# GpSimd makes the scan's input of five of the 32 states in SBUF, from rows of B spread by DMA

## Chip, cores and metric

One Trainium2 chip, one program on all 8 cores; each core works on 2 of the 16 images and nothing passes between cores. The time is device microseconds of the slowest core, from launch to the last output. Engines: TensorE (PE in the rows, its weight loads PEld), VectorE (DVE), ScalarE (ACT), GpSimd (POOL), SyncE (SP), which issues all DMAs here.

## The reference, cut to what matters

Per image: 36 patch tokens, a class token and 77 text tokens make a sequence of 114 tokens of 192 channels. A two-directional selective scan (Mamba) block with a residual follows, then an attention block with three experts. The part around the change, for each direction (forward; backward with its own weights):

```python
def step(h, inp):                       # over the 114 tokens
    u_t, dt_t, B_t, C_t = inp           # u, dt: 384 channels; B, C: 16 states
    dA = jnp.exp(dt_t[..., None] * A)
    h = h * dA + dt_t[..., None] * B_t[:, None, :] * u_t[..., None]
    y = jnp.einsum('bdn,bn->bd', h, C_t)
    return (h, y)
```

## The kernel before, in words

A core holds its 2 x 114 = 228 tokens along the free axis (NT) and channels on the partitions: 384 channels are 3 blocks (DK) of 128, so one state of one direction is an instruction of 128 x 684. States are numbered S = 0 to 31: 0 to 15 forward, 16 to 31 backward. For each S:

- **TensorE** (spread_b) spreads row B[n] over the 128 partitions into PSUM (b_row, two slots), by a matmul of a selecting column with the bf16 parts of B; two states at a time, once VectorE has used up the pair before.
- **VectorE** (scan_input, L557) multiplies dtu = dt * u with it: bu(S), in PSUM, two slots.
- **ScalarE** (decay, L334) makes dA = exp(dt * A), three instructions per state, up to 8 states ahead.
- **VectorE** (scan, L570) runs h = dA * h + bu along the tokens: hs, in SBUF, four slots.
- **GpSimd** (L293) multiplies hs with row C[n], spread over the partitions in SBUF (cbc): hc, four slots. For the last two states VectorE does that itself (L597).
- **TensorE** (add) sums hc over the states in PSUM; it may use hc(S) when GpSimd has made it, and GpSimd may write hc(S) when the sum of S-4 is done.

Each engine runs its own list in the order written, and semaphores order them among each other. VectorE's list takes states in pairs: scan(S), scan(S+1), then scan_input(S+2), scan_input(S+3). In pairs 5 and 6 two steps of the backward softplus lie in between (L583, L588), and GpSimd has its counterparts behind hc of states 11 and 12 (L299, L303). Ahead of the scans GpSimd builds diagonal matrices (L251), and VectorE makes dt (L544) and dtu (L547).

Rows of C reach cbc by way of DRAM: once x_proj's result is in SBUF (rows), SP copies the 16 rows of C to c_rows and, when that has landed, issues two broadcasts to 128 partitions, states 0 and 1 first, then the other 14 (L211, L218); once per direction. Behind the scans come gating, output projection, the second layer norm and attention, mostly TensorE, with VectorE and ScalarE in short steps.

Of the kernel before, what the change touches and what calls it, by code (L numbers as in the profile page):

```python
# [14 lines left out]
ALU = mybir.AluOpType  # L15
# [4 lines left out]
NT = B * T  # L20
NPATCH, KP, KB = 36, 768, 6
CP, CK = 96, 2
DI, DK, NS, RANK = 384, 3, 16, 12
NX = 2 * NS + RANK
MID, LOW = 64, 96
NTD = DK * NT
STEPS = 2 * NS
# [5 lines left out]
NDA, NBU, NHS, NHC = 8, 2, 4, 4  # L33
# [18 lines left out]
Y_ORDER = (2, 0, 1)  # L52
CONV_POOL = 2
WARM = 8
SETS = "natural_log_exp_and_others"


def fusion_block(nc, pat_in, wtok_in, c96_in, txt_in, win_in, c128_in, wdt_in, wout_in, wqk_in, wvp_in, wg2_in,
                 qc_in, mask_in, back_in, out, c_rows):
    ctx = ExitStack()  # L60
    with ctx:
# [4 lines left out]
        wtok = sb("wtok", [128, KB, C])  # L66
# [35 lines left out]
        negA = sb("negA", [128, 2, DK, NS])  # L102
        diagD = sb("diagD", [128, 2 * DK, 128])
        diagC = sb("diagC", [128, DK * 4, 128])
# [12 lines left out]
        rows = sb("rows", [64, 2, NT])  # L117
# [6 lines left out]
        dtu = sb("dtu", [128, 2, DK, NT])  # L124
        dA = sb("dA", [128, 2, NDA, NTD])
        hs = sb("hs", [128, NHS, NTD])
# [13 lines left out]
        rscl = sb("rscl", [T, B, E])  # L140
        probT = sb("probT", [T, B, E, T])

        cenO, scaled, fin, rstdS, q0 = cenA, tap, hT, spe[:, 0, :], spr[0:HD, 0, :]

        ps = ctx.enter_context(nc.psum_tensor("ps", [128, 8, 512], F32))
# [7 lines left out]
        def bu(S):  # L153
            return line[:, (S % NBU) * 1024:(S % NBU) * 1024 + NTD]
# [24 lines left out]
        def taps_done(k, i):  # L179
# [3 lines left out]
        names = ("vo0 vo1 mask_bias rstdS masked sc1 lnA lnO conv00 conv01 ld_pat ld_wtok0 ld_wtok1 ld_96 "  # L183
                 "ld_txt ld_win ld_winz ld_128 ld_wdt ld_wout ld_tail const zero_col ones cen tap u warm sel "
                 "patch tok cenA sqA varA rstdA xnA inp xinc conv conv2 diagc0 diagc1 cv1 xcs xp rows0 rows1 "
                 "high0 mid0 low0 high1 mid1 low1 less0 less1 c_out c_in0 c_in1 c_in2 c_in3 negA0 negA diag "
                 "dtp xabs xexp xlog w w1 r dtv dtuv x1 spread bu dA hs hc hc_last ysum ysum_last skip zp zs "
                 "wvp wvo yg opc cenO sqO varO rstdO xnO qke g1e glp gm1 gm2 gex wmean woutc small vp q0 sc mx "
                 "pe_ pn ptp pte mix fin outd scaled proj cenh hc_two").split()
        s = {n: ctx.enter_context(nc.semaphore("s_" + n)) for n in names}  # L190
        block = ctx.enter_context(nc.Block())

        @block.sync
        def _(sp):
            half = KB // 2
            sp.dma_start(pat[:], pat_in).then_inc(s["ld_pat"], 16)
            for h in range(2):
                sp.dma_start(wtok[:, h * half:(h + 1) * half, :], wtok_in[:, h * half:(h + 1) * half, :])\
                  .then_inc(s["ld_wtok%d" % h], 16)
            sp.dma_start(c96[:], c96_in).then_inc(s["ld_96"], 16)  # L200
            sp.dma_start(hT[:].rearrange("p k (b t) -> p (k b) t", t=T)[:, :, NPATCH + 1:T], txt_in)\
              .then_inc(s["ld_txt"], 16)
            sp.dma_start(win[:, :, 0:DI], win_in[:, :, 0:DI]).then_inc(s["ld_win"], 16)
            sp.dma_start(c128[:], c128_in).then_inc(s["ld_128"], 16)
            sp.dma_start(wdt[2 * NS:NX + 1, :, :], wdt_in).then_inc(s["ld_wdt"], 16)
            sp.dma_start(wout[:], wout_in).then_inc(s["ld_wout"], 16)
            sp.dma_start(win[:, :, DI:2 * DI], win_in[:, :, DI:2 * DI]).then_inc(s["ld_winz"], 16)

            for d in range(2):
                sp.wait_ge(s["rows%d" % d], 1)  # L210
                sp.dma_start(c_rows[d], rows[NS:2 * NS, d, :]).then_inc(s["c_out"], 16)  # L211
                if d == 0:
                    for dst, src in ((wvp, wvp_in), (wqk, wqk_in), (qc, qc_in), (mask, mask_in), (back, back_in)):
                        sp.dma_start(dst[:], src).then_inc(s["ld_tail"], 16)
                    sp.dma_start(wg2[HD:CM, :], wg2_in).then_inc(s["ld_tail"], 16)
                sp.wait_ge(s["c_out"], 16 * (d + 1))
                for k, (n0, n1) in enumerate(((0, C_FIRST), (C_FIRST, NS))):
                    sp.dma_start(cbc[:, d, n0:n1, :],  # L218
                                 c_rows[d:d + 1, n0:n1, :].to_broadcast([128, n1 - n0, NT]))\
                      .then_inc(s["c_in%d" % (2 * d + k)], 16)  # L220
            for b in range(B):
                for m in range(CK):
                    sp.wait_ge(s["fin"], CK * b + m + 1)
                    sp.dma_start(out[:, m, b * T:(b + 1) * T], fin[:, m, b * T:(b + 1) * T]).then_inc(s["outd"], 16)
            sp.wait_ge(s["outd"], 16 * B * CK)
# [7 lines left out]
        def _(gp):  # L233
# [34 lines left out]
            x = xin[:, CONV_POOL, :]  # L268
# [18 lines left out]
            for S in range(LAST - 1):  # L287
                d, n = divmod(S, NS)
                gp.wait_ge(c_load(S), 16)
                gp.wait_ge(s["hs"], S + 1)  # L290
                if S >= NHC:
                    gp.wait_ge(s["ysum"], S - NHC + 1)
                gp.tensor_tensor(hc[:, S % NHC, :].rearrange("p (i n) -> p i n", i=DK),  # L293
                                 hs[:, S % NHS, :].rearrange("p (i n) -> p i n", i=DK),
                                 cbc[:, d, n:n + 1, :].to_broadcast([128, DK, NT]), ALU.mult).then_inc(s["hc"], 1)
                if S == POOL_AT["u"]:
                    gp.wait_ge(s["xlog"], DK + 1)
                    gp.wait_ge(s["w1"], DK + 1)
                    gp.tensor_tensor(flat(spl[:]), flat(spl[:]), flat(spw[:]), ALU.subtract).then_inc(s["u"], 1)  # L299
                if S == POOL_AT["dtu"]:  # L300
                    gp.wait_ge(s["dtv"], DK + 1)
                    gp.wait_ge(s["xcs"], 2 * DK)
                    gp.tensor_tensor(flat(dtu[:, 1, :, :]), flat(dt[:, 1, :, :]), flat(xc[:, 1, :, :]), ALU.mult)\  # L303
                      .then_inc(s["dtuv"], 1)
# [167 lines left out]
        def _(ve):  # L472
# [76 lines left out]
            def scan_input(S):  # L549
                d, n = divmod(S, NS)  # L550
                if n == 0:
                    ve.wait_ge(s["dtuv"], DK if d == 0 else DK + 1)
                if S % 2 == 0:
                    ve.wait_ge(s["spread"], S + 2)
                if S >= NBU:
                    ve.wait_ge(s["hs"], S - NBU + 1)
                ve.tensor_tensor(bu(S).rearrange("p (i n) -> p i n", i=DK), dtu[:, d, :, :],  # L557
                                 b_row(S).rearrange("p (o n) -> p o n", o=1).to_broadcast([128, DK, NT]), ALU.mult)\
                  .then_inc(s["bu"], 1)

            def scan(S):
                d, n = divmod(S, NS)
                ve.wait_ge(s["dA"], DK * (S + 1))
                ve.wait_ge(s["bu"], S + 1)
                if S >= NHS:
                    ve.wait_ge(s["hc"], S - NHS + 1)  # L566
                o, a, b_ = hs[:, S % NHS, :], dA[:, d, n % NDA, :], bu(S)
                if d:
                    o, a, b_ = o[:, ::-1], a[:, ::-1], b_[:, ::-1]
                ve.tensor_tensor_scan(o, a, b_, 0.0, op0=ALU.mult, op1=ALU.add).then_inc(s["hs"], 1)  # L570

            scan_input(0)
            for pair in range(STEPS // 2):
                S = 2 * pair
                scan(S)
                if S == 0:
                    scan_input(1)
                scan(S + 1)

                if pair == DVE_AT["r"]:  # L580
                    ve.wait_ge(s["xexp"], DK + 1)
                    ve.wait_ge(s["x1"], 2)
                    ve.scalar_tensor_tensor(flat(spr[:]), flat(dt[:, 1, :, :]), 0.0, flat(spe[:]), ALU.max, ALU.add)\  # L583
                      .then_inc(s["r"], 1)
                if pair == DVE_AT["dt"]:
                    ve.wait_ge(s["r"], DK + 1)
                    ve.wait_ge(s["u"], DK + 1)
                    ve.tensor_tensor(flat(dt[:, 1, :, :]), flat(spr[:]), flat(spl[:]), ALU.add).then_inc(s["dtv"], 1)  # L588
                if S + 2 < STEPS:
                    scan_input(S + 2)  # L590
                    scan_input(S + 3)

            ve.wait_ge(c_load(LAST), 16)
            ve.wait_ge(s["ysum"], LAST - NHC + 1)
# [133 lines left out]
        def _(pe):  # L728
# [49 lines left out]
            def spread_b(S):  # L778

                d, n = divmod(S, NS)  # L780
                if S >= 2 and S % 2 == 0:
                    pe.wait_ge(s["bu"], S)
                mm(b_row(S), sel[:, n:n + 1].to_broadcast([128, 128]), b_parts[:, d, :], True, True)\
                  .then_inc(s["spread"], 1)

# [24 lines left out]
            pe.wait_ge(s["warm"], 1)  # L810
            keep_warm(WARM, 3)

# [44 lines left out]
            def between(at):  # L857
# [13 lines left out]
                if at in PE_AT["centre"]:  # L871

                    m = PE_AT["centre"].index(at)
                    pe.wait_ge(s["wvo"], E)
                    if m:
                        pe.wait_ge(s["bu"], STEPS)
                    centre(hT, lambda m: bank(CEN[m], CM), "cenh", (m,), CM)
                if at in PE_AT["skip"]:

                    i = PE_AT["skip"].index(at)  # L880
# [5 lines left out]
                if at in PE_AT["wvp"]:  # L886

                    e = PE_AT["wvp"].index(at)
# [10 lines left out]
            for pair in range(STEPS // 2):  # L899
                S = 2 * pair  # L900
# [186 lines left out]
```

## Time and profile before

| | us |
|---|---|
| median of 3 runs | 135.82 (135.75 to 137.57) |
| span of the profiled execution, slowest core (core 6) | 134.0 |
| spans of the 8 cores in it | 129.4 to 134.0 |
| busy, of that span: TensorE | 104.2 (78%) |
| VectorE | 103.8 (77%) |
| GpSimd | 69.0 (51%) |
| ScalarE | 66.9 (50%) |

The span runs from the first to the last instruction of the core; what a run adds around it is in the median, which is 1.8 us above it. The rows are of core 6. A row of the timeline gives the start and the length of one instruction or of several alike in a row (x2), as recorded; a record can begin before the one in front of it ends. L followed by a number is the line in the listing above.

### The profile page before, as it was taken

The numbers are of one execution on the slowest core, as the hardware profiler recorded it, in microseconds if no ns is written. First come the engines' busy times: TensorE is split into PE (matmuls) and PEld (weight loads), VectorE is DVE, ScalarE is ACT, GpSimd is POOL, SyncE is SP. The second block draws the span as 40 slices with busy tenths as digits, with TensorE's granted clock in tenths as the row PEclk, the third lists the DMA queues.
The fourth block names the chain that finished last, engine by engine and source line by source line (L and its number), as shares of the span: only waits on it lengthen the run. The fifth ranks groups of instructions, "written<-read, shape, count | busy, mean of one in ns | idle before, by whom it ended". The sixth has DMA issues, their size and how long they took to land. (4 is left out here: it accounts for less than half of the span.)

```text
span 134.0 us, 1398 instructions; the slowest of 8 cores (129.4 to 134.0 us)
## 1 busy us (share of the span) xinstructions
PE 104.2 (78%) x420; PEld 72.3 (54%) x420; DVE 103.8 (77%) x153; ACT 66.9 (50%) x167; POOL 69.0 (51%) x64
## 2 busy tenths in 40 slices
PE   6799998996128886959376969998856585999993
PEld 2387868885026344526245635654444262686992
DVE  0011729529999999999999999999999998445951
ACT  3001180882999893999119605279950000274820
POOL 7004637007545866886979886688668730030000
PEclk9999999999965899999997797799999999999999
DMA  3995000066950189000000000000000000000002
GB/s 108 192 296 171 0 0 0 0 148 112 279 252 2 11 135 419 0 0 0 2 0 0 5 0 0 0 0 0 0 0 0 0 0 0 0 0 7 0 0 52
DMA packets 3381, 7.34 MB, mean 55 GB/s; under 512 B 1439, under 2 KB 2433, under 8 KB 3118
## 3 DMA queue, kind: packets, MB, share of 16 engines
q1 hardware_dynamic: 3374, 7.26, 19.9%
q8 instruction: 3, 0.05, 0.2%
q14 instruction: 4, 0.03, 0.1%
HBM read 7.05 MB, written 0.20 MB: 54 GB/s over the span
## 5 line engine op out<-in xcount | busy, mean ns | idle before, releaser
L293 POOL TENSOR_TENSOR hc<-hs,cbc 128x684 f32<-128x684 f32 x30 | 49.9, 1683 | 18.7 <-DVE hs L570 15.0
L570 DVE TENSOR_TENSOR_SCAN hs<-dA,ps 128x684 f32<-128x684 f32 x32 | 48.7, 1558 | 0.2
L730 PE MATMUL ps<-hc,c 128*128 128x228 f32 (+1 forms) x124 | 42.9, 490 | 1.5 <-DVE hc L604 1.5
L334 ACT ACTIVATE dA<-dt,negA 128x226 f32<-128x226 f32 x96 | 37.3, 472 | 8.5 <-DVE dt L588 5.7
L730 PEld LDWEIGHTS ps<-hc,c 128*128 128x128 f32 x124 | 24.5, 207 | 10.5 <-issue 7.0
L557 DVE TENSOR_TENSOR ps<-dtu,ps 128x684 f32<-128x684 f32 x32 | 26.1, 855 | 0.0
L730 PE MATMUL ps<-b_parts,sel 128*128 128x228 bf16 x32 | 6.3, 281 | 20.5 <-DVE ps L557 19.1
L730 PEld LDWEIGHTS ps<-b_parts,sel 128*128 128x128 bf16 x32 | 2.1, 101 | 30.9 <-DVE ps L557 25.7
L428 ACT ACTIVATE sq<-cenA 96x228 f32<-96x228 f32 x2 | 0.8, 393 | 17.3 <-DVE cenA L614 17.3
L251 POOL TENSOR_TENSOR diagC<-c 128x512 f32<-128x512 f32 x3 | 3.1, 1037 | 8.8 <-DMA c<-in_c 8.8
L730 PE MATMUL ps<-hT,c 96*96 96x228 f32 (+1 forms) x16 | 5.2, 480 | 2.5 <-DVE ps L557 1.9
L730 PE MATMUL ps<-xin,diagC 128*128 128x228 f32 (+3 forms) x24 | 6.7, 436 | 0.6 <-DVE xin L505 0.6
L344 ACT ACTIVATE sq<-cenA 96x228 f32<-96x228 f32 x2 | 0.8, 392 | 11.8 <-DVE cenA L489 11.8
L311 POOL TENSOR_TENSOR xnO<-cenA,rstd 96x456 f32<-96x456 f32 x1 | 1.1, 1149 | 10.6 <-ACT rstd L321 10.6
L476 DVE TENSOR_TENSOR hT<-c 96x4 f32<-96x4 f32 x1 | 0.2, 161 | 8.1 <-DMA c<-in_c 8.1
L730 PEld LDWEIGHTS ps<-xin,diagC 128*128 128x128 f32 x24 | 5.4, 238 | 1.6 <-issue 1.2
L424 ACT ACTIVATE wvo<-ps 97x384 f32<-97x384 f32 x3 | 1.5, 490 | 9.6 <-PE ps L730 9.6
L281 POOL TENSOR_TENSOR spl<-spl,spw 128x228 f32<-128x228 f32 x3 | 2.0, 667 | 7.6 <-DVE spw L535 7.6
L730 PEld LDWEIGHTS ps<-hT,c 96*96 96x96 f32 (+1 forms) x16 | 3.3, 221 | 4.0 <-issue 3.3
L730 PE MATMUL ps<-cenA,win 96*128 96x228 f32 x12 | 5.1, 595 | 0.0
L730 PEld LDWEIGHTS ps<-pat,wtok 128*96 128x96 f32 x24 | 3.9, 279 | 1.7 <-issue 1.7
L730 PE MATMUL ps<-pat,wtok 128*96 128x72 f32 x24 | 4.1, 369 | 0.8 <-DMA wtok<-in_wtok 0.8
(155 smaller groups left out, 154.4 us busy)
## 6 DMA issues: line engine op xcount, KB each, us to landing
cbc<-c_rows SPq DMA_DIRECT2D x2, 1596.0 KB, 8.5
wtok<-in_wtok SPq DMA_DIRECT2D x2, 288.0 KB, 5.1
win<-in_win SPq DMA_DIRECT2D x2, 288.0 KB, 7.4
c<-in_c SPq DMA_DIRECT2D x1, 522.0 KB, 7.9
cbc<-c_rows SPq DMA_DIRECT2D x2, 228.0 KB, 4.7
wqk<-in_wqk SPq DMA_DIRECT2D x1, 312.0 KB
wvp<-in_wvp SPq DMA_DIRECT2D x1, 289.5 KB
wout<-in_wout SPq DMA_DIRECT2D x1, 288.0 KB, 7.7
```

What stands on the lines that cost most here:

```text
L251: gp.tensor_tensor(dst, ident.rearrange("p (o n) -> p o n", o=1).to_broadcast([128, n, 128]), src.rearrange("p (a o) -> p a o", o=1).to_br ...
L281: gp.tensor_tensor(spl[:, i, :], spl[:, i, :], spw[:, i, :], ALU.subtract).then_inc(s["u"], 1)
L293: gp.tensor_tensor(hc[:, S % NHC, :].rearrange("p (i n) -> p i n", i=DK), hs[:, S % NHS, :].rearrange("p (i n) -> p i n", i=DK), cbc[:, d, ...
L311: gp.tensor_tensor(xnO[0:CP, :, :], cenO[0:CP, :, :], rstd[0:CP, :].rearrange("p (o n) -> p o n", o=1).to_broadcast([CP, CK, NT]), ALU.mult)\
L334: ac.activation(bt(dA[:, d, n % NDA, i * NT:(i + 1) * NT])[:, :, lo:hi], bt(dt[:, d, i, :])[:, :, lo:hi], ACT.Exp, scale=negA[:, d, i, n:n ...
L344: ac.activation(sq[:, m, :], cenA[0:CP, m, :], ACT.Square).then_inc(s["sqA"], 1)
L424: ac.activation(flat(wvo[:, e, :, :]), bank(PREP, CP + 1, CK * C), ACT.Copy).then_inc(s["wvo"], 1)
L428: ac.activation(sq[:, m, :], cenO[0:CP, m, :], ACT.Square).then_inc(s["sqO"], 1)
L476: ve.tensor_tensor(h4[:, :, :, 0], cls.rearrange("p (k o) -> p k o", o=1).to_broadcast([CP, CK, B]), pos[:, :, 0:1].to_broadcast([CP, CK, ...
L557: ve.tensor_tensor(bu(S).rearrange("p (i n) -> p i n", i=DK), dtu[:, d, :, :], b_row(S).rearrange("p (o n) -> p o n", o=1).to_broadcast([1 ...
L570: ve.tensor_tensor_scan(o, a, b_, 0.0, op0=ALU.mult, op1=ALU.add).then_inc(s["hs"], 1)
L730: return pe.matmul(o, w, x, start=start, stop=stop, **kw)
```

## The change

GpSimd makes the scan's input of states 9, 18, 21, 24 and 27: the product of dtu and the spread row of B, in SBUF (bu_sb, two slots, over the memory of diagC). It does so in its list right behind hc of the state two before. The five rows of B come to it by DMA: SP now copies all 32 rows of B and C to c_rows, and broadcasts the five rows to 128 partitions (bbc, over the memory of the patch weights), one DMA each, behind the broadcasts of C of their direction. VectorE and TensorE leave out the product and the spread of these states, and VectorE's scan of such a state waits for GpSimd's product and reads it from SBUF. The counts that others wait for are changed to fit.

```diff
+BU_POOL = (9, 18, 21, 24, 27)
+BU_AHEAD = 2
...
+        bbc = wtok[:].rearrange("p k c -> p (k c)")[:, 0:len(BU_POOL) * NT].rearrange("p (n t) -> p n t", t=NT)
+        bu_sb = diagC[:].rearrange("p a n -> p (a n)")[:, 0:2 * NTD].rearrange("p (k n) -> p k n", k=2)
+        def dve_made(S):
+            return S - sum(1 for x in BU_POOL if x < S)
+        def spreads(S):
+            return dve_made(S)
...
-                sp.dma_start(c_rows[d], rows[NS:2 * NS, d, :]).then_inc(s["c_out"], 16)
+                sp.dma_start(c_rows[d], rows[0:2 * NS, d, :]).then_inc(s["c_out"], 16)
...
-                                 c_rows[d:d + 1, n0:n1, :].to_broadcast([128, n1 - n0, NT]))\
+                                 c_rows[d:d + 1, NS + n0:NS + n1, :].to_broadcast([128, n1 - n0, NT]))\
                       .then_inc(s["c_in%d" % (2 * d + k)], 16)
+                for k, S in enumerate(BU_POOL):
+                    if S // NS == d:
+                        if k == 0:
+                            sp.wait_ge(s["patch"], 1)
+                        sp.dma_start(bbc[:, k:k + 1, :],
+                                     c_rows[d:d + 1, S % NS:S % NS + 1, :].to_broadcast([128, 1, NT]))\
+                          .then_inc(s["b_in"], 16)
...
+                if S + BU_AHEAD in BU_POOL:
+                    k = BU_POOL.index(S + BU_AHEAD)
+                    e = (S + BU_AHEAD) // NS
+                    gp.wait_ge(s["b_in"], 16 * sum(1 for x in BU_POOL if x // NS <= e))
+                    gp.wait_ge(s["dtuv"], DK if e == 0 else DK + 1)
+                    gp.wait_ge(s["cv1"], CONV_POOL)
+                    if k >= 2:
+                        gp.wait_ge(s["hs"], BU_POOL[k - 2] + 1)
+                    gp.tensor_tensor(bu_sb[:, k % 2, :].rearrange("p (i n) -> p i n", i=DK), dtu[:, e, :, :],
+                                     bbc[:, k:k + 1, :].to_broadcast([128, DK, NT]), ALU.mult)\
+                      .then_inc(s["bu_pool"], 1)
...
-                if S % 2 == 0:
-                    ve.wait_ge(s["spread"], S + 2)
+                ve.wait_ge(s["spread"], spreads(S // 2 * 2 + 2))
...
-                ve.wait_ge(s["bu"], S + 1)
+                if S in BU_POOL:
+                    ve.wait_ge(s["bu_pool"], BU_POOL.index(S) + 1)
+                else:
+                    ve.wait_ge(s["bu"], dve_made(S + 1))
...
-                o, a, b_ = hs[:, S % NHS, :], dA[:, d, n % NDA, :], bu(S)
+                o, a = hs[:, S % NHS, :], dA[:, d, n % NDA, :]
+                b_ = bu_sb[:, BU_POOL.index(S) % 2, :] if S in BU_POOL else bu(S)
...
-                if S + 2 < STEPS:
-                    scan_input(S + 2)
-                    scan_input(S + 3)
+                for nxt in (S + 2, S + 3):
+                    if nxt < STEPS and nxt not in BU_POOL:
+                        scan_input(nxt)
...
-                if S >= 2 and S % 2 == 0:
-                    pe.wait_ge(s["bu"], S)
+                if S in BU_POOL:
+                    return
+                if S >= 2:
+                    pe.wait_ge(s["bu"], dve_made(S // 2 * 2))
...
-                        pe.wait_ge(s["bu"], STEPS)
+                        pe.wait_ge(s["bu"], dve_made(STEPS))
...
-    c_rows = nc.dram_tensor("c_rows", (2, NS, NT), _mybir.dt.float32, kind="Internal").ap()
+    c_rows = nc.dram_tensor("c_rows", (2, 2 * NS, NT), _mybir.dt.float32, kind="Internal").ap()
```

## Rows read from the trace of the kernel before

**Rows 1.** The page's table in 40 slices of 3.35 us: busy tenths of two engines.
```profile
DVE  0011729529999999999999999999999998445951
POOL 7004637007545866886979886688668730030000
```
**Rows 2.** The chain of waits: its shares by line, and its first piece behind the scans.
```profile
by line: PE ps L730 12.0%; DVE ps L557 10.1%; DVE hs L570 10.1%; issue 9.2%; DVE hc L597 1.2%; PE ps L982 0.5%; DVEq L566 0.4%; ACT g L436 0.4%; ACT rstd L319 0.3%; DVE cenA L614 0.3%; DVE hc L604 0.3%; ACT rstd L321 0.3%; DVE tap L619 0.3%
...
112.43 3.52 PE ps L730 x14
```
**Rows 3.** Timeline of VectorE, states 16 to 19: start, us taken, line, operation.
```profile
74.39 1.62 DVE L557 TENSOR_TENSOR ps<-dtu,ps 128x684 f32<-128x684 f32 x2
75.93 3.04 DVE L570 TENSOR_TENSOR_SCAN hs<-dA,ps 128x684 f32<-128x684 f32 x2
78.89 1.62 DVE L557 TENSOR_TENSOR ps<-dtu,ps 128x684 f32<-128x684 f32 x2
80.42 3.03 DVE L570 TENSOR_TENSOR_SCAN hs<-dA,ps 128x684 f32<-128x684 f32 x2
```
**Rows 4.** Durations in ns by line, shortest/median/longest, then first and last start.
```profile
L570 DVE TENSOR_TENSOR_SCAN hs<-dA,ps x32: 1545/1564/1579, 36.9 to 108.9; 128x684 f32<-128x684 f32 x32
L557 DVE TENSOR_TENSOR ps<-dtu,ps x32: 846/856/875, 35.9 to 106.6; 128x684 f32<-128x684 f32 x32
L293 POOL TENSOR_TENSOR hc<-hs,cbc x30: 1650/1661/2293, 38.6 to 106.2; 128x684 f32<-128x684 f32 x30
```
**Rows 5.** Timeline of GpSimd, states 16 to 19; in brackets the idle time before.
```profile
77.63 3.29 POOL L293 TENSOR_TENSOR hc<-hs,cbc 128x684 f32<-128x684 f32 x2 [1.12 <-DVE hs L570]
79.24 1.67 POOL L293 TENSOR_TENSOR hc<-hs,cbc 128x684 f32<-128x684 f32 x1
```
**Rows 6.** Timeline around states 8 and 9, GpSimd and VectorE.
```profile
53.04 3.29 POOL L293 TENSOR_TENSOR hc<-hs,cbc 128x684 f32<-128x684 f32 x2 [1.22 <-DVE hs L570]
...
54.30 1.63 DVE L557 TENSOR_TENSOR ps<-dtu,ps 128x684 f32<-128x684 f32 x2
...
55.83 3.04 DVE L570 TENSOR_TENSOR_SCAN hs<-dA,ps 128x684 f32<-128x684 f32 x2
```
**Rows 7.** Timeline of 31.9 to 35.9 us, GpSimd and VectorE.
```profile
31.89 0.66 POOL L281 TENSOR_TENSOR spl<-spl,spw 128x228 f32<-128x228 f32 x1 [0.28 <-DVE spw L535]
31.97 1.14 DVE L544 TENSOR_TENSOR dt<-spr,spl 128x228 f32<-128x228 f32 x2
...
33.60 1.70 POOL L251 TENSOR_TENSOR diagD<-c 128x768 f32<-128x768 f32 x1
...
33.89 1.97 DVE L547 TENSOR_TENSOR dtu<-dt,xc 128x228 f32<-128x228 f32 x2
```
**Rows 8.** Durations as in rows 4, of VectorE instructions with two SBUF inputs.
```profile
L544 DVE TENSOR_TENSOR dt<-spr,spl x3: 382/396/832, 32.0 to 33.6; 128x228 f32<-128x228 f32 x3
L547 DVE TENSOR_TENSOR dtu<-dt,xc x2: 383/1021/1659, 33.9 to 35.5; 128x228 f32<-128x228 f32 x2
L597 DVE TENSOR_TENSOR hc<-hs,cbc x2: 839/847/855, 110.3 to 111.1; 128x684 f32<-128x684 f32 x2
```
**Rows 9.** Timeline of 62 to 66 us, GpSimd and VectorE.
```profile
62.02 3.91 POOL L293 TENSOR_TENSOR hc<-hs,cbc 128x684 f32<-128x684 f32 x2 [1.21 <-DVE hs L570]
...
63.28 1.13 DVE L583 SCALAR_TENSOR_TENSOR spr<-dt,spe 128x684 f32<-128x684 f32 x1
```
**Rows 10.** SP's timeline, and the DMA table: KB each, median us to landing.
```profile
30.78 0.82 SPq L218 DMA_DIRECT2D cbc<-c_rows  x2
...
45.36 1.53 SPq L218 DMA_DIRECT2D cbc<-c_rows  x2
...
cbc<-c_rows SPq DMA_DIRECT2D x2, 1596.0 KB, 8.5
```
**Rows 11.** Two stretches: length, TensorE busy, granted clock, DMA share, GB/s.
```profile
36.00:45.00 9.00, 5.37 (x16) 0.62 0.33 140
...
110.00:118.00 8.00, 6.35 (x27) 1.00 0.00 0
```

More of the change, by code:

```diff
@@ L185, in fusion_block @@
                  "patch tok cenA sqA varA rstdA xnA inp xinc conv conv2 diagc0 diagc1 cv1 xcs xp rows0 rows1 "
-                 "high0 mid0 low0 high1 mid1 low1 less0 less1 c_out c_in0 c_in1 c_in2 c_in3 negA0 negA diag "
+                 "high0 mid0 low0 high1 mid1 low1 b_in bu_pool less0 less1 c_out c_in0 c_in1 c_in2 c_in3 negA0 negA diag "
                  "dtp xabs xexp xlog w w1 r dtv dtuv x1 spread bu dA hs hc hc_last ysum ysum_last skip zp zs "
```

## The prediction

> **What bounds the kernel now.** I read the share table first: VectorE is at 9 tenths or more in every slice from the ninth to the thirty-third, while GpSimd has room in most of them [rows 1]. The chain of waits comes second: from 70.7 us to the end of the scans it holds nothing but VectorE's lines, and only then TensorE [rows 2]. (Where that view prints a scan pair as 1.49 and then 1.33 of "issue", the timeline shows two scans back to back, so this is VectorE's work.) Third, the timeline of VectorE in that stretch: two products of 1.62 together, two scans of 3.04 together, and again, with no idle time noted between them. The scans of two pairs start at 75.93 and 80.42, so a pair of states costs 4.49 us [rows 3]: 0.77 for each product (75.93 less 74.39, halved) and 1.48 for each scan (78.89 less 75.93, halved), next to recorded durations of 0.86 and 1.56 [rows 4], since each instruction starts before the record of the one in front of it ends. Last, GpSimd in the same stretch: two hc instructions, 3.29 together, and 1.1 to 1.2 of idle time before them, until the next scan is done [rows 5, 6]. So the time of these 70 us is the sum of VectorE's instructions, and GpSimd has 1.2 us free in each pair.
>
> **What is removed.** Five of the 32 products leave VectorE: 5 x 0.77 = 3.85 us, the whole gain that is to be had if nothing waits. Five of TensorE's 32 spreads of a row of B go too; these lie beside the scans and give nothing.
>
> **What is added: one GpSimd instruction for each of the five.** No row shows a product of dtu with a row of B on GpSimd. The nearest row has the same shape, two SBUF inputs and a spread row as the second: hc at 1.65 to 1.66 [rows 4]. I take 1.62 from start to start, as in hc's pairs, and 1.66 where the end counts; it is bounded by 1.6 and 1.7.
>
> **Where it stands on GpSimd.** It is queued behind hc of the state two before, and hc of the state just before it comes behind it. That decides more than its duration. Let s be the start of the first scan of a pair. GpSimd starts hc of that state at s + 1.70 and that of the second at s + 3.31 (scan at 75.93; GpSimd at 77.63 and 79.24) [rows 3, 5].
> - States 18 and 24 come first in their pairs. hc starts at s + 1.70, the product ends at 1.70 + 1.62 + 1.66 = s + 4.98, and with 0.1 for the semaphore (scan's recorded end to GpSimd's start is 0.1 to 0.2) the scan may start at s + 5.08. It started at s + 4.49 before; without its own product VectorE is there at s + 3.72 and waits.
> - States 9, 21 and 27 come second. hc starts at s + 3.31, the product ends at s + 6.59, the scan may start at s + 6.69. Before it was s + 4.49 + 1.49 = s + 5.98.
>
> So even with nothing else, each moved state is 0.59 (first) or 0.71 (second) later than in the kernel before: the wait of 1.3 to 1.5 us takes back the 0.77 and more. The sum is 2 x 0.59 + 3 x 0.71 = 3.3 us, slower. Behind the waiting scan stand all of VectorE's further products and scans, and hc, ScalarE's decays and the sums wait for these; nothing else is ready to fill the gap. For state 9 the rows are there one by one: products at 54.30, scans at 55.83, hc of 6 and 7 from 53.04 to 56.33 [rows 6]; the product of state 9 would fill 56.3 to 57.95, and its scan began at 57.32.
>
> **The scan then has two SBUF inputs.** Today its second input is in PSUM, and its 32 durations lie between 1545 and 1579 ns, whether GpSimd works or not [rows 4]. In the new form it reads dA and bu_sb, both in SBUF. What a VectorE instruction with two SBUF inputs meets is seen in three places. The dt sum that starts at 31.97, 0.08 behind a GpSimd instruction (31.89, 0.66), takes 832 ns where the same one takes 382 to 396 [rows 7, 8]: it ends 0.25 after GpSimd does. The dtu product at 33.89, behind GpSimd's 33.60 to 35.30, takes 1659 ns where its twin takes 383 [rows 7, 8]: again it ends 0.25 behind. The softplus step at 63.28 takes 1.13 and ends 0.74 after hc's first instruction does, and the hc behind it grows to 2293 ns [rows 4, 9]; the same size takes 847 with GpSimd idle [rows 8]. So the two take turns for whole instructions: the later one ends at the other's end plus its own time less 0.1, and at a change of turn the one that asked first goes.
>
> By the time the product has ended, hc of the state before is ready (its scan ended 0.7 or more earlier) and GpSimd starts it without a gap, 0.03 ahead of the product's recorded end, while the scan's semaphore needs about 0.1. So I take hc to have its turn first. The scan then ends at the end of three GpSimd instructions in a row plus 1.56 - 0.12 = 1.44:
> - first of a pair: 1.70 + 1.62 + 1.62 + 1.66 + 1.44 = s + 8.04, before s + 4.49 + 1.55 = s + 6.04: 2.00 late
> - second of a pair: 3.31 + 1.62 + 1.62 + 1.66 + 1.44 = s + 9.65, before s + 7.53: 2.12 late
>
> After it VectorE goes on at once, and GpSimd has no backlog but hc of that scan, so the next pair starts in step again and the losses add up: 2 x 2.00 + 3 x 2.12 = **10.4 us**.
>
> On this point the Trainium skill, "SBUF — State Buffer", section "Who interferes with whom", says that any VectorE instruction with two SBUF inputs contends with a GpSimd instruction that reads SBUF, and that whichever starts first holds the shared ports for its whole duration. The rows agree for sums, products and the softplus step; none has a scan in that form. By that rule the sum is 10.4; if the scan were exempt it would be 3.3.
>
> **Costs that I put at nothing.** The copy of the rows to DRAM doubles (32 rows in place of 16), and five broadcasts of one state each join SP's queue, behind the big loads of cbc that they follow: those are issued from 30.78 and 45.36, and the largest lands in 8.5 us [rows 10]. State 9's row is thus in by some 41 us and needed at 56.3; the other four by 56 and needed at 79. Cover of 15 us or more; past that each us late is a us lost. SP has nothing else until the output. The waits on dtuv, cv1 and hs in front of the product are met long before. TensorE's sums come later with hc, but hc has four buffers. TensorE gets longer gaps; its granted clock was 0.62 in 36 to 45 us, but 1.00 in 110 to 118 us, where its chain behind the last scan begins [rows 2, 11]; the last moved state is four scans ahead of that chain, so I take no change, with up to 2 us as the bad end.
>
> **The sum.** Span 134.0 + 10.4 = 144.4. The median of the runs, 135.82, is 1.8 above that span; I carry this over: 146.2 us.
>
> **Rivals.**
> 1. *The scan gets its turn ahead of hc.* For it: at 63.28 to 64.41 VectorE did get in between two hc's [rows 9], though it had asked 0.4 before hc's first instruction ended. Against it: here it asks 0.1 after. Then 9, 18 and 24 lose 0.71, 0.59 and 0.59; but hc is held back, so that 21 and 27, each three states on, find GpSimd 1.4 behind and lose 2.1 each: 6.1 us, 141.9.
> 2. *The scan does not take turns with GpSimd at all.* For it: no scan in the trace was ever lengthened [rows 4]. Against it: none of these has two SBUF inputs. Then 3.3 us remain: 139.1, at the edge of what can be told from no change.
> 3. *The products are ready in time, and it is not slower.* GpSimd's free 1.2 us in a pair [rows 5, 6] speak for it. For a state second in its pair VectorE arrives at 5.98 - 0.77 = s + 5.21, so hc and product would have to fit into 5.21 - 3.31 = 1.9 us, 0.95 each; that is the point from which it decides. The shortest hc is 1.65 [rows 4]. With 3.85 saved it gives 132.0.
> 4. *Something worse joins:* late rows of B, or the tail at a lower clock: 148 and up.
>
> **How the numbers follow.** Forecast 0.66, rival 1 0.12, rival 2 0.14, rival 3 0.04, rival 4 0.04. Its own range is 144.7 to 147.7 (0.3 either way for each of the five states). The range that holds 8 in 10 takes in rival 1 and the near end of rival 4: 141.0 to 148.5. A measurement of this kernel can tell about 2%, 2.7 us, from no change. Faster by that: 0.04 (rival 3). Within it: 0.06 (part of rival 2, whose 139.1 falls below 138.5 if the semaphore costs nothing and the product is at its lower bound). Slower: 0.90.
>
> **What would show it.** In the new trace: (a) VectorE, without a gap before, has five idle or blocked stretches, one ahead of or inside each moved scan; (b) the five scans are recorded with about 3 us in place of 1.56, ending about 1.44 behind a GpSimd hc; a scan of 1.6 that starts right behind the product is rival 2, or with an hc of 3 us beside it, rival 1; (c) GpSimd's product at 1.65; (d) the pair of a moved state takes 6.5 us in place of 4.49; (e) the part behind the last scan is the same. It is wrong if GpSimd makes the product ahead of the hc in front of it, if products are much shorter than hc, or if scans don't lengthen.

## The result, and the profile after

The changed kernel takes 145.82 us (median of 4 runs, 145.48 to 146.16) against 135.78 for the kernel before: 1.0814 times as long, 95% interval 1.0762 to 1.0865. The forecast was 146.2. Some executions of either kernel take longer on one half of the chip, at a lower granted clock of TensorE; the ratios and their intervals, here and below, leave these out, the medians do not.

In the span of the slowest core (144.3 us, core 1; that run took 146.16) the loss lies in one place. From VectorE's first product to its first hc the kernel before takes 35.89 to 110.33, 74.44 us ([rows 3] show the rhythm of this stretch); the changed one takes 36.01 to 120.64, 84.63 us: 10.19 more, and 10.07 to 10.22 more on the eight cores. What comes after that, to the end of the span, is 23.67 before and 23.66 after. The two ends of the stretch, before and then after:

```profile
35.89 0.88 DVE L557 TENSOR_TENSOR ps<-dtu,ps 128x684 f32<-128x684 f32 x1
...
110.33 1.62 DVE L597 TENSOR_TENSOR hc<-hs,cbc 128x684 f32<-128x684 f32 x2
```

```profile
36.01 0.87 DVE L587 TENSOR_TENSOR ps<-dtu,ps 128x684 f32<-128x684 f32 x1
...
120.64 1.62 DVE L631 TENSOR_TENSOR hc<-hs,cbc 128x684 f32<-128x684 f32 x2
```

VectorE's timeline of the changed kernel, around states 9 and 18 (start, us taken; the counterparts of [rows 3, 6]):

```profile
54.41 0.85 DVE L587 TENSOR_TENSOR ps<-dtu,ps 128x684 f32<-128x684 f32 x1
55.35 1.58 DVE L604 TENSOR_TENSOR_SCAN hs<-dA,ps 128x684 f32<-128x684 f32 x1
58.13 2.98 DVE L604 TENSOR_TENSOR_SCAN hs<-dA,diagC 128x684 f32<-128x684 f32 x1 [1.20 <-ACT dA L365]
61.03 1.62 DVE L587 TENSOR_TENSOR ps<-dtu,ps 128x684 f32<-128x684 f32 x2
...
78.19 3.04 DVE L604 TENSOR_TENSOR_SCAN hs<-dA,ps 128x684 f32<-128x684 f32 x2
81.33 0.88 DVE L587 TENSOR_TENSOR ps<-dtu,ps 128x684 f32<-128x684 f32 x1
83.21 2.96 DVE L604 TENSOR_TENSOR_SCAN hs<-dA,diagC 128x684 f32<-128x684 f32 x1 [1.00 <-POOL diagC L324]
86.09 1.55 DVE L604 TENSOR_TENSOR_SCAN hs<-dA,ps 128x684 f32<-128x684 f32 x1
```

GpSimd's of the same places; L324 is the new product, its output named after the memory it lies in (the counterparts of [rows 5, 6]):

```profile
53.16 3.29 POOL L313 TENSOR_TENSOR hc<-hs,cbc 128x684 f32<-128x684 f32 x2 [1.21 <-DVE hs L604]
56.39 1.66 POOL L324 TENSOR_TENSOR diagC<-dtu,wtok 128x684 f32<-128x684 f32 x1
57.99 1.68 POOL L313 TENSOR_TENSOR hc<-hs,cbc 128x684 f32<-128x684 f32 x1
61.24 1.66 POOL L313 TENSOR_TENSOR hc<-hs,cbc 128x684 f32<-128x684 f32 x1 [1.58 <-DVE hs L604]
...
79.89 1.65 POOL L313 TENSOR_TENSOR hc<-hs,cbc 128x684 f32<-128x684 f32 x1 [1.08 <-issue]
81.49 1.63 POOL L324 TENSOR_TENSOR diagC<-dtu,wtok 128x684 f32<-128x684 f32 x1
83.07 1.65 POOL L313 TENSOR_TENSOR hc<-hs,cbc 128x684 f32<-128x684 f32 x1
```

And the scans by what they read, shortest/median/longest in ns (the counterpart of [rows 4]):

```profile
L604 DVE TENSOR_TENSOR_SCAN hs<-dA,ps x27: 1545/1565/1580, 37.0 to 119.2; 128x684 f32<-128x684 f32 x27
L604 DVE TENSOR_TENSOR_SCAN hs<-dA,diagC x5: 2960/2969/2977, 58.1 to 108.8; 128x684 f32<-128x684 f32 x5
```

Read state 9 across the first two. The product ends at 58.05 and the scan, which waited for it, begins at 58.13. GpSimd, though, began hc of state 8 at 57.99 already; that ends at 59.67, and the scan ends 1.44 later, at 61.11: half of its 2.98 is waiting inside the instruction. State 18 shows the same. (The view puts the wait of 1.20 down to ScalarE's dA, the other semaphore of that scan; at state 18 the product is named, and on cores 3, 4 and 5 at all five scans.) While the scan then runs GpSimd has nothing to do: 1.58 idle, waiting for that very scan. VectorE idles 5.6 us ahead of the five scans, they are 7.0 longer in all, and five products are gone. On all eight cores each of the five scans takes 2.96 to 2.98.

### The profile page after: what moved, and what is told of

It reads as the page before. It is cut to its first block and busy times, and to the rows that moved or that the text cites. A ratio compares the mean times of both kernels' runs of the same rounds, so it can differ in the third digit from the quotient of the medians.

```text
span 144.3 us, 1411 instructions; the slowest of 8 cores (140.3 to 144.3 us)
## 1 busy us (share of the span) xinstructions
PE 109.9 (76%) x415; PEld 74.4 (52%) x415; DVE 108.4 (75%) x148; ACT 66.9 (46%) x167; POOL 77.1 (53%) x69
## 5 line engine op out<-in xcount | busy, mean ns | idle before, releaser
L764 PE MATMUL ps<-hc,c 128*128 128x228 f32 (+1 forms) x124 | 47.0, 525 | 1.2 <-POOL hc L313 1.1
L604 DVE TENSOR_TENSOR_SCAN hs<-dA,ps 128x684 f32<-128x684 f32 x27 | 41.4, 1561 | 0.5
L764 PEld LDWEIGHTS ps<-hc,c 128*128 128x128 f32 x124 | 26.3, 223 | 12.7 <-issue 6.8
L587 DVE TENSOR_TENSOR ps<-dtu,ps 128x684 f32<-128x684 f32 x27 | 22.3, 857 | 0.2
L604 DVE TENSOR_TENSOR_SCAN hs<-dA,diagC 128x684 f32<-128x684 f32 x5 | 14.8, 2969 | 5.6 <-POOL diagC L324 3.2
L324 POOL TENSOR_TENSOR diagC<-dtu,wtok 128x684 f32<-128x684 f32 x5 | 8.2, 1641 | 0.0
L764 PE MATMUL ps<-hT,c 96*96 96x228 f32 (+1 forms) x16 | 6.0, 536 | 2.4 <-DVE ps L587 1.9
```

Of the source, the lines that this page charges most:

```text
L324: gp.tensor_tensor(bu_sb[:, k % 2, :].rearrange("p (i n) -> p i n", i=DK), dtu[:, e, :, :], bbc[:, k:k + 1, :].to_broadcast([128, DK, NT]) ...
L764: return pe.matmul(o, w, x, start=start, stop=stop, **kw)
```

## The experiments

Each table row gives the median and that of the kernel before in the same batch, the ratio of the two with its 95% interval where there is one, and the length of the stretch from VectorE's first product to its first hc on each of the eight cores of the one execution that was profiled, less the 74.44 of the kernel before. That last number leaves out all that differs between runs outside the scans. In the kernel before seven cores lie within 0.02 of 74.44; core 2 takes 1.35 more, as VectorE waits there 1.24 for TensorE's spread of a row of B (state 10). Cores that stand above the others by 0.3 to 1.8 in the table have such a wait too, other than in the run scan first.

| run | median, before | ratio | stretch, against 74.44 |
|---|---|---|---|
| the change | 145.82, 135.78 | 1.0814 [1.0762, 1.0865] | +10.1 to +10.2 |
| turns only | 136.83, 136.04 | 1.0051 [1.0014, 1.0088] | +0.73 to +0.78 |
| wait only | 139.24, 136.04 | 1.0250 [1.0170, 1.0329] | +3.25 to +3.44 (cores 0 and 4 +3.7) |
| scan first | 145.92, 136.04 | 1.0698 [1.0583, 1.0814] | +6.9 to +7.0 on four cores, +10.1 to +10.2 on four |
| rows only | 135.68, 136.04 | 0.9941 [0.9887, 0.9994] | -0.01 to +0.03 (core 3 +0.96) |
| two, first of pair | 139.69, 135.29 | 1.0338 [1.0274, 1.0401] | +3.9 (core 3 +5.1, core 6 +4.9) |
| five, four ahead | 139.57, 135.29 | none given | +4.1 (core 0 +1.5, core 7 +5.3) |
| three, four ahead | 133.95, 135.29 | 0.9894 [0.9846, 0.9943] | -1.73 to -1.76 (core 4 -0.27, core 7 0.0) |
| five, copied to PSUM | 132.87, 135.29 | 0.9820 [0.9769, 0.9872] | -2.8 to -2.9 on five cores, -1.0 to -1.1 on three |
| four, copied to PSUM | 133.37, 135.57 | 0.9840 [0.9783, 0.9897] | -2.27 to -2.29 (core 3 -1.38) |

**Turns only**: VectorE makes all products, five of them into SBUF.

```diff
+BU_SBUF = (9, 18, 21, 24, 27)
         def bu(S):
+            if S in BU_SBUF:
+                return diagC[:].rearrange("p a n -> p (a n)")[:, 0:NTD]
```

> VectorE makes all 32 products as in the kernel before, but puts those of the five states in SBUF; GpSimd makes none, and no wait and no DMA is added. So the five scans have two SBUF inputs and nothing else changes. If such a scan and a GpSimd instruction take turns: the scans of 18 and 24 ask at s + 4.49, while hc of the state before holds until s + 4.9, and lose 0.4 each (recorded 1.95 in place of 1.56); those of 9, 21 and 27 ask ahead of that hc, lose nothing, and the hc beside them is recorded with about 2.9. Sum 0.8 us: 136.6, and the trace with these lengths. If a scan takes no turns: 135.8, all scans 1.56, all hc 1.66. If it takes turns but costs more than the waiting (slower scan from SBUF): over 137.

Its rows, the scan of state 18 and the hc beside the scan of state 9:

```profile
80.35 1.93 DVE L575 TENSOR_TENSOR_SCAN hs<-dA,diagC 128x684 f32<-128x684 f32 x1
57.45 2.79 POOL L296 TENSOR_TENSOR hc<-hs,cbc 128x684 f32<-128x684 f32 x1 [1.21 <-PE ps L735]
L575 DVE TENSOR_TENSOR_SCAN hs<-dA,diagC x5: 1548/1554/1929, 57.2 to 100.5; 128x684 f32<-128x684 f32 x5
```

So a scan with two SBUF inputs does take turns with GpSimd, in both orders: 18 and 24 wait for an hc, and at 9, 21 and 27 the hc waits for the scan. By itself that costs 0.4 for each of two states. The shortest, 1548, is as short as a scan that reads PSUM: the second SBUF input has no price of its own.

**Wait only**: GpSimd makes its five products and the scans wait for them, but read VectorE's.

```diff
                 if S in BU_POOL:
                     ve.wait_ge(s["bu_pool"], BU_POOL.index(S) + 1)
-                else:
-                    ve.wait_ge(s["bu"], dve_made(S + 1))
+                ve.wait_ge(s["bu"], S + 1)
...
-                b_ = bu_sb[:, BU_POOL.index(S) % 2, :] if S in BU_POOL else bu(S)
+                b_ = bu(S)
```

> GpSimd makes the five products as in the changed kernel and the five scans wait for them, but VectorE makes all 32 products too, and every scan reads VectorE's product in PSUM: the wait without the second SBUF input. Queue theory: the scans of 18 and 24 start 0.59 late, those of 9, 21 and 27 0.71 late; 3.3 us in all, 139.1; VectorE idle some 0.6 to 0.7 ahead of each of the five scans, which are recorded with 1.56. If the loss of 10 us came from the wait alone and not from taking turns: 145.8. If GpSimd's extra instructions cost nothing: 135.8.

The scans of 9 and 18 in it:

```profile
58.66 1.58 DVE L603 TENSOR_TENSOR_SCAN hs<-dA,ps 128x684 f32<-128x684 f32 x1 [0.63 <-POOL diagC L324]
...
82.33 3.05 DVE L603 TENSOR_TENSOR_SCAN hs<-dA,ps 128x684 f32<-128x684 f32 x2 [0.45 <-POOL diagC L324]
```

The wait alone costs 3.25 to 3.44 (3.3 expected; 0.3 more on the two cores where TensorE's spread is late too), the turns alone 0.76, the two together 10.2. They don't add: the wait ends where GpSimd has its next instruction ready, and so it moves the scan from a place where it loses 0 to 0.4 to one where it loses a whole hc.

**Scan first**: GpSimd holds back the hc of the state before until the scan is done.

```diff
-                gp.wait_ge(s["hs"], S + 1)
+                gp.wait_ge(s["hs"], S + 2 if S + 1 in BU_POOL else S + 1)
```

> The changed kernel, but GpSimd waits with hc of the state just before each of the five until that state's scan is done, so the scan runs right behind the product and never behind that hc. Theory of turns: the five scans are recorded with 1.56, 9, 18 and 24 lose 0.6 to 0.7 each; the hc held back make GpSimd late for 21 and 27, which lose 2.1 to 2.4 each: 6.1 to 6.9 us, 141.9 to 142.7. If the order at the change of turn is of no matter: 145.8, as the changed kernel. If the held back hc costs more than the turn gains: over 146.

The total missed what was expected and came to 145.92, next to the 145.8 that was written down for the case that the order at the change of turn is of no matter. The trace tells the two apart: all five scans run without a lost turn, 1.58 each. What holds four of the cores up is one other instruction, the backward softplus step, on core 0 and then on core 2 of the same execution:

```profile
65.05 4.57 DVE L617 SCALAR_TENSOR_TENSOR spr<-dt,spe 128x684 f32<-128x684 f32 x1
```

```profile
64.03 1.35 DVE L617 SCALAR_TENSOR_TENSOR spr<-dt,spe 128x684 f32<-128x684 f32 x1
```

Core 0's GpSimd at that time:

```profile
60.77 6.53 POOL L313 TENSOR_TENSOR hc<-hs,cbc 128x684 f32<-128x684 f32 x4 [1.81 <-DVE hs L604]
67.25 1.64 POOL L330 TENSOR_TENSOR spl<-spl,spw 128x684 f32<-128x684 f32 x1
```

The step asks at 65.05, inside the third of these four hc (64.02). It is passed over by the fourth hc and by the softplus product behind it, and ends 0.73 after that product does. On core 2 it got its turn after the third hc. Four cores went one way (4.55 to 4.57), four the other (1.19 to 1.36). The five scans themselves did as expected, and the loss is 6.9 to 7.0 where the softplus step was not held. Of the 7.0 that the scans lost inside, about half is spent again: GpSimd is later with the held hc, and VectorE idles 9.0 us ahead of the five scans (core 2) in place of 5.6.

**Rows only**: the DMAs of the change on the kernel before.

> The kernel before with the change's DMAs alone (32 rows to DRAM, five more broadcasts), and nothing made from them. Cover theory: no change, 135.8 within 1%. If the added DMAs are part of the loss (late rows of C for the first states, a busy queue): some of the 10 us, over 137, with GpSimd or VectorE waiting for cbc in the trace.

Nothing, to 0.03 us of the stretch on seven cores; on core 3 VectorE waited 0.86 for TensorE's spread, as core 2 of the kernel before does. The DMAs are covered. (The ratio is 0.6% under 1, for which the scans give no reason.)

**Two states, 18 and 24** (`BU_POOL = (18, 24)`, else as changed).

> The changed kernel with two moved states only, 18 and 24, each first of its pair, two states ahead as in the change. The forecast's sum says 2 x 2.00 = 4.0 us, 139.8. If a fixed cost of the change (DMA, clock) holds part of the 10 us: more than 141. If the loss were only in states second of their pair, or came with the backlog of several moved states: under 138.

3.86 to 3.94 on six cores, 2 x 1.95; on cores 3 and 6 VectorE waited another 1.03 and 0.81 for TensorE's spread of state 10, ahead of both moved states. The loss goes by the state, with no fixed part that shows.

**Five states, products four states ahead** (`BU_AHEAD = 4`, and the product in GpSimd's list behind its softplus and dtu steps).

> The changed kernel with each product on GpSimd four states ahead in place of two (behind hc of the state four before): the wait for the product is gone, the five scans still have two SBUF inputs, and GpSimd has a backlog of ready instructions in 16 to 27. If at a change of turn the one that asked first goes: VectorE is held by some 0.8 us in all, 136.8. If VectorE gets its turn only where GpSimd's next instruction is not ready well ahead of the end of the one running (what the 4.57 us softplus step behind four hc in a row suggests): 3.7 us, 139.7, and in the trace scans of the moved states of 3 us and more behind two or three GpSimd instructions in a row. If the loss was the wait for the product alone: 3.85 gained, 132.

The longest scans, and GpSimd beside the second of them:

```profile
79.46 4.52 DVE L604 TENSOR_TENSOR_SCAN hs<-dA,diagC 128x684 f32<-128x684 f32 x1
...
94.74 5.57 DVE L604 TENSOR_TENSOR_SCAN hs<-dA,diagC 128x684 f32<-128x684 f32 x1
```

```profile
92.35 4.92 POOL L313 TENSOR_TENSOR hc<-hs,cbc 128x684 f32<-128x684 f32 x3
97.20 1.66 POOL L333 TENSOR_TENSOR diagC<-dtu,wtok 128x684 f32<-128x684 f32 x1
```

The products are ready 2.3 us and more before their scans here. The scan of state 24 asks at 94.74, inside the second of the three hc, and is passed over by the third and by a product, until GpSimd has run dry at 98.86; that of state 18 is passed over by one product. The scans of 21 and 27, and of 9, each second in its pair, meet a GpSimd that is out of work and take 1.56. So in this run the second reading of the turns holds on seven cores: a scan with two SBUF inputs got in only where GpSimd's next instruction was not ready. Core 0 shows that readiness alone does not decide it:

```profile
86.89 3.04 DVE L604 TENSOR_TENSOR_SCAN hs<-dA,ps 128x684 f32<-128x684 f32 x2
...
90.82 2.31 DVE L604 TENSOR_TENSOR_SCAN hs<-dA,diagC 128x684 f32<-128x684 f32 x1
```

```profile
90.03 1.67 POOL L313 TENSOR_TENSOR hc<-hs,cbc 128x684 f32<-128x684 f32 x1
...
91.64 2.94 POOL L313 TENSOR_TENSOR hc<-hs,cbc 128x684 f32<-128x684 f32 x1
```

There the scan of 24 asks inside the second hc just as on the other cores, but gets in behind it, ahead of the third, whose scan had ended at 89.93, 1.6 us before, and whose buffer was free; the third hc is held instead (2.94). The scan of 27 does the same on that core, with 2.26, ahead of an hc that had been ready for 3.0 us. Why core 0 differs is not shown.

**Three states, 9, 21 and 27, four ahead**, the ones that met no queue.

> As the run four states ahead, with three moved states only (9, 21, 27), each second of its pair and far enough apart for GpSimd to catch up. Its scan asks right behind the scan before it, ahead of hc of that state, and so gets its turn. Both rules of turn say the same: 3 x 0.77 saved and nothing lost, 2.2 us, 133.6. If GpSimd falls behind all the same, or each scan with two SBUF inputs waits: 136 to 139.

```profile
54.32 0.85 DVE L587 TENSOR_TENSOR ps<-dtu,ps 128x684 f32<-128x684 f32 x1
55.26 1.58 DVE L604 TENSOR_TENSOR_SCAN hs<-dA,ps 128x684 f32<-128x684 f32 x1
56.76 1.56 DVE L604 TENSOR_TENSOR_SCAN hs<-dA,diagC 128x684 f32<-128x684 f32 x1
```

No wait for a product and no lost turn on any core: the 24 moved scans take 1.556 or 1.557. The kernel is 1.1% faster than before by the ratio, whose interval stays under 1 but within the 2% that a measurement of this kernel can tell; on cores 4 and 7 a wait for TensorE's spread, 1.4 and 1.6 us, takes the gain back. And 1.73 is 0.58 for each state, not 0.77: with one product in front of the scans in place of two, the scan starts 0.94 after it, not 0.77, since now it stands directly behind the product that it reads. The kernel before has the same hop of 0.95 at its second state, where the lists do not yet go by pairs:

```profile
38.37 0.85 DVE L557 TENSOR_TENSOR ps<-dtu,ps 128x684 f32<-128x684 f32 x1
39.32 1.58 DVE L570 TENSOR_TENSOR_SCAN hs<-dA,ps 128x684 f32<-128x684 f32 x1
```

**Five states, copied to PSUM by ScalarE**, four ahead.

```diff
+                        ac.wait_ge(s["bu_pool"], k + 1)
+                        ac.wait_ge(s["hs"], S - NBU + 1)
+                        ac.activation(bu(S), bu_sb[:, k % 2, :], ACT.Copy).then_inc(s["bu_copy"], 1)
...
-                    ve.wait_ge(s["bu_pool"], BU_POOL.index(S) + 1)
+                    ve.wait_ge(s["bu_copy"], BU_POOL.index(S) + 1)
```

> Five moved states, products four states ahead, and ScalarE copies each product from SBUF to the scan's slot in PSUM (five copies of 128 x 684, about 0.8 us each on an engine with idle time), so that the scans have one SBUF input again. With neither the wait nor the turns left, VectorE saves 5 x 0.77 and may wait 0.2 for copies: 3.6 us, 132.2. If ScalarE's list or GpSimd's backlog becomes the bound: 135 to 138. If the five products on GpSimd cost time by themselves: over 136.

With one SBUF input no scan waits for a turn (on all cores the 32 scans take 1.545 to 1.580), although GpSimd works without a gap from 68.8 us to the end of the scans (core 3). This is the lowest time of all versions, 1.8% under the kernel before by the ratio; its interval lies under 1 and reaches to both sides of 2%. 2.8 to 2.9 of the expected 3.6 came, 0.57 a state. On cores 2, 3 and 6 it was only 1.0 to 1.1, for another reason (core 3, first the wait, then length of two stretches, TensorE's busy time, granted clock, DMA share and GB/s):

```profile
57.50 1.65 DVE L597 TENSOR_TENSOR ps<-dtu,ps 128x684 f32<-128x684 f32 x2 [1.64 <-PE ps L774]
```

```profile
43.00:52.00 9.00, 6.90 (x24) 0.87 0.76 208
52.00:60.00 8.00, 8.00 (x16) 0.51 0.24 58
```

In 52 to 60 us the granted clock is 0.51, the lower of TensorE's two levels (1.2 of 2.4 GHz) nearly throughout; TensorE has no idle time there, and VectorE waits for its spread. The kernel before has such a wait too, 1.2 on core 2, where the granted clock of the same 8 us is 0.54.

**The same without state 9**, to see whether that wait swallows what state 9 saves.

> As the run with ScalarE's copies, without state 9: only 18, 21, 24 and 27 are moved. In that run VectorE waited 1.6 us for TensorE's spread of state 10 on the slowest cores, in a stretch where the granted clock was 0.51. If that wait swallows what state 9 saves: the same time as with five states, 132.9 within 1%, VectorE waiting 0.8 or less at that place. If state 9 does save its 0.77: 133.6 and up. If ScalarE's copy of state 9 causes the wait (it stands ahead of steps for the backward direction): faster than with five states, 132.0, no wait at that place.

The stretch is 0.6 longer where TensorE is not in the way, as one state fewer should make it; the one core that waits there (core 3) does so for 0.8 in place of 1.6 to 1.7, and its stretch is 0.3 shorter than that of the waiting cores with five. The two medians come from different batches and their ratios overlap, so whether state 9 is worth having in the slowest core's time stays open.

## Why the prediction held, and where it did not

- **The bound.** VectorE's list set the time, and all that the change did to it shows in the total: stretch +10.2, median +10.0, the rest of the span unchanged. (Its full slices run from the tenth, not the ninth, which has 2 tenths [rows 1]; nothing hangs on that.)
- **GpSimd's product** was put at 1.62 from start to start and 1.66 to the end: 1.58 to 1.60 and 1.63 to 1.66.
- **Its place in the queue.** The wait by itself was put at 3.3; the run that isolates it gave 3.25 to 3.44 on the six cores without a further wait.
- **The scan's turns.** No row of before had such a scan; it was taken to behave as the sums and products with two SBUF inputs. The change (2.97 in place of 1.56) and the run with turns only show it. The rule of the Trainium skill, "SBUF — State Buffer", section "Who interferes with whom", that a VectorE instruction with two SBUF inputs contends with a GpSimd instruction that reads SBUF, covers such a scan, and the trace agrees (2.97). The Trainium skill has in the same page's section "Summary: rules for kernel authors" that the later one is blocked until the first finishes; where GpSimd had more instructions ready the later one was often blocked longer (4.57 and 5.57 us, above), and the measurement decides.
- **Sizes.** State 9's scan ends at s + 9.66 (said 9.65; s is 51.45), state 18's at s + 7.98 (said 8.04; s is 78.19). A state that is first in its pair cost 1.95 (the run with two states) where 2.00 was said, one that is second (10.2 - 3.9) / 3 = 2.1 where 2.12 was said, so the sum, 10.4 against 10.2, is not right by errors that cancel.
- **Costs at nothing.** The DMAs cost nothing, but their cover was smaller than said: the five broadcasts land 10.9 to 12.8 us after their issue, the first of which is at 31.4, so state 9's row is in by some 44, not 41; it is needed at 56.4. The last is issued at 48.2 and in by 61, not 56; the first of these four is needed at 81.5. The part behind the last scan took no longer, though its granted clock was 0.96 (121 to 144 us, core 1), with 1.00 in the kernel before.
- **A statement that fell:** that at a change of turn the one that asked first goes. One row of before showed it [rows 9]; with GpSimd's next instruction ready, the softplus step (on four cores of eight) and the scans of 18 and 24 in the run four states ahead were passed over by one or two further instructions. The forecast did not rest on it, as it gave hc the first turn in any case, for its own reason. Rival 1 did rest on it: forced in the scan-first run, its order cost 6.9 to 7.0 on half of the cores and 10.2 on the other half, not 6.1.
- **A term that was mis-sized:** "3.85, the whole gain that is to be had". A product saved is worth 0.58, five are worth 2.9; the 0.77 was the rhythm of two products ahead of two scans, where neither waits for the one directly in front. The first states of the kernel before had the longer hop, 0.95. In the changed kernel the waits cover this; rival 3's 132.0 would have been 133.

How the 10.2 comes about: 3.25 is the wait, by the run with the wait only, and 7.0 is waiting inside the scans (5 x 1.4, the changed kernel's rows). Counted by idle time it is 5.6 ahead of the scans and 7.0 inside them, less the 3.85; the 1.4 that is missing in that count may be the longer hops and the overlap of records, which is argued and not shown.

What stays open is which of the two goes when GpSimd's next instruction is ready before its current one ends. With 0.14 us to spare (the softplus step of the kernel before) VectorE went first on all eight cores; with 0.4 (the scan-first run) four cores did one thing and four the other; with more, in the run four states ahead, GpSimd went first on all cores at state 18 and on seven at state 24, and VectorE on core 0 at states 24 and 27.

## What to carry to other kernels

Before giving an idle engine a share of the bound engine's work, count from its queue, not from its idle time: what stands ahead of the new instruction, what is ready behind it, and when the consumer gets there. An instruction whose operand moves from PSUM to SBUF may become one that takes turns with another engine, and against an engine with a queue it can be passed over several times. Here three states issued four ahead, or five copied back into PSUM, turned a loss of 8% into a gain of 1.1% and 1.8%, small enough that the length of the scans' stretch shows it better than the total.

## What the runs showed of the hardware that was not expected

A VectorE instruction with two SBUF inputs can be passed over by two further GpSimd instructions behind the one that it met: a softplus step took 4.57 us (alone some 0.85, an estimate from the 0.73 by which it ends behind GpSimd and from the 0.847 of a product of its size [rows 8]), a scan 5.57 (alone 1.56). It is not always so: on one core of eight the same scan got in ahead of an hc that was ready. A scan that stands directly behind the product that it reads starts 0.94 after that product's start; where another product stands between the two, it starts 0.77 after the one in front. ScalarE's copy of 128 x 684 from SBUF to PSUM takes 0.72 to 0.75 us.
